# The order of score products and transposes in an attention and expert layer

## The diff under test

The four score products of a tile are issued back to back. The transposes of the other tile follow in a pair (groups 0 and 1), and the other two groups are set between later work. In the first part of the step, `places` and `turn_xn2` move ahead of the third group and of `weigh`. Only TensorE's list changes.

```diff
                         scores(b, half, par, 0, k)
                     if k == 0 and has(-2):
                         project(b - 2)
-                    if k < 3 and has(-1):
-                        turn_probs(b - 1, 1, k)
+                if has(-1):
+                    turn_probs(b - 1, 1, 0)
+                    turn_probs(b - 1, 1, 1)
                 if starting(b):
                     turn_x(1)
                     query(1)
-                if has(-1):
-                    weigh(b - 1, earlier, 1 - par, range(0, 4))
-                    turn_probs(b - 1, 1, 3)
-                    weigh(b - 1, earlier, 1 - par, range(4, 6))
                 if has(-3):
                     places(b - 3, 1 - par)
                 if has(-2):
                     turn_xn2(b - 2, par)
-                for k in range(SB):
-                    if has(0):
+                if has(-1):
+                    turn_probs(b - 1, 1, 2)
+                    weigh(b - 1, earlier, 1 - par, range(0, 4))
+                    turn_probs(b - 1, 1, 3)
+                    weigh(b - 1, earlier, 1 - par, range(4, 6))
+                if has(0):
+                    for k in range(SB):
                         scores(b, half, par, 1, k)
-                        turn_probs(b, 0, k)
-                    if k == 1 and has(-2):
-                        logits(b - 2)
+                    turn_probs(b, 0, 0)
+                    turn_probs(b, 0, 1)
+                if has(-2):
+                    logits(b - 2)
                 if has(1) and not starting(b):
                     turn_x(b + 1)
+                if has(0):
+                    turn_probs(b, 0, 2)
                 if has(-1):
                     weigh(b - 1, earlier, 1 - par, range(6, 9))
+                if has(0):
+                    turn_probs(b, 0, 3)
                 if has(1) and not starting(b):
                     query(b + 1)
```

## The computation

```python
x = x + tanh(g_xattn) * xattn(ctx, ctx, layernorm(x))
x = x + tanh(g_ffn) * ffn(layernorm(x))
# xattn
probs = softmax((q @ Wq.T + bq) @ (ctx @ Wk.T).T * scale)
out = (probs @ (ctx @ Wv.T + bv)) @ Wo.T + bo
# ffn
logits = x @ router_w.T          # the best expert of each token
out = onehot-chosen expert(x * sigmoid(top logit)) + shared expert(x)
```

## Where the time went without the edit

| quantity | value |
| --- | --- |
| time, median of 3 runs | 416.22 us (416.07 to 416.66) |
| time of the profiled execution | 415.71 us |
| its span in the profile | 413.9 us |
| TensorE matmul (PE) busy | 381.0 us, 92% |
| TensorE weight load (PEld) busy | 291.4 us, 70% |
| VectorE (DVE) busy | 251.2 us, 61% |
| ScalarE (ACT) busy | 196.3 us, 47% |
| score products (L962) | 256 instructions, 110.9 us |
| transposes of probabilities (L972) | 416 instructions, 66.7 us |
| maxima of half a tile's scores (L639, DVE) | 64 instructions, mean 986 ns |

### Profiler output for the unedited kernel

How to read it: one execution, slowest core, us unless ns; L and a number is a source line. 1 busy time by engine, 2 the same in 40 slices (tenths; PEclk the granted TensorE clock), 3 DMA queues, 4 the chain that set the end, 5 groups by cost and what they waited for, 6 DMA issues and landing times. The chain is left out here.

```text
span 413.9 us, 8366 instructions
## 1 busy us (share of the span) xinstructions
PE 381.0 (92%) x2040; PEld 291.4 (70%) x2041; DVE 251.2 (61%) x862; ACT 196.3 (47%) x483; POOL 166.0 (40%) x285
## 2 busy tenths in 40 slices
PE   2779999999999999999999999989989999997865
PEld 2347787777877777877877777767768766664754
DVE  2526557767767767767767766555856644442455
ACT  1244544554564564564564464446545544443331
POOL 4201103354455455445445343435405555555400
PEclk9989999999999999999999999999999999999898
DMA  7920413514504505415405402030212222211164
GB/s 234 357 85 2 159 44 117 205 41 165 190 24 181 182 28 183 169 37 188 159 37 174 168 5 92 15 109 20 63 41 73 78 64 64 65 56 34 45 228 167
DMA packets 22171, 44.96 MB, mean 109 GB/s; under 512 B 3008, under 2 KB 14928, under 8 KB 22016
## 3 DMA queue, kind: packets, MB, share of 16 engines
q1 hardware_dynamic: 19744, 39.70, 29.3%
q0 software_dynamic: 2400, 4.94, 3.5%
HBM read 36.87 MB, written 7.76 MB: 108 GB/s over the span
## 5 line engine op out<-in xcount | busy, mean ns | idle before, releaser
L962 PE MATMUL ps_s<-ctx_raw,q_t 128*128 128x512 f32 (+2 forms) x256 | 110.9, 518 | 4.0 <-ACT probs L494 3.3
L986 PE MATMUL ps_o<-probs_t_all,ctx_rows_all 128*128 128x256 f32 (+1 forms) x416 | 99.2, 379 | 0.0
L986 PEld LDWEIGHTS ps_o<-probs_t_all,ctx_rows_all 128*128 128x128 f32 (+1 forms) x416 | 76.5, 190 | 12.0
L639 DVE TENSOR_REDUCE mx<-ps_s 128x1 f32<-128x768 f32 x64 | 63.1, 986 | 25.8 <-PE ps_s L962 25.2
L501 ACT ACTIVATE probs_t_all<-ps_t 128x512 f32<-128x512 f32 x64 | 38.2, 597 | 79.6 <-PE ps_t L972 79.6
L972 PEld LDWEIGHTS ps_t<-ident,probs 128*128 128x128 f32 (+1 forms) x416 | 52.3, 142 | 31.3 <-issue 24.2
L494 ACT ACTIVATE probs<-ps_s,neg_max 128x768 f32<-128x768 f32 x64 | 59.1, 926 | 30.1 <-DVE neg_max L642 30.1
L972 PE MATMUL ps_t<-ident,probs 128*128 128x128 f32 (+1 forms) x416 | 66.7, 274 | 0.2 <-ACT probs_t_all L501 0.2
L428 POOL DMA_INDIRECT sorted_x<-xs,row_new x32 | 33.0, 1032 | 54.6 <-DVE row_new L729 43.0
L591 ACT ACTIVATE ctx_raw<-ps_s 128x256 f32<-128x256 f32 x71 | 27.2, 384 | 57.2 <-PE ps_s L1126 57.1
L463 POOL DMA_INDIRECT token_y<-probs,number_out x39 | 38.3, 981 | 38.4 <-DVE numbers L887 17.3
(11 more groups left out here) (144 smaller groups left out, 580.1 us busy)
## 6 DMA issues: line engine op xcount, KB each, us to landing
ctx_raw<-ctx_t SPq DMA_DIRECT2D x16, 800.5 KB, 6.2
ctx_rows_all<-ctx_n SPq DMA_DIRECT2D x16, 768.0 KB
probs<-sorted_x SPq DMA_DIRECT2D x39, 64.5 KB, 1.8
w_raw<-expert_gu SPq DMA_DIRECT2D x8, 256.0 KB, 5.0
probs_t_all<-token_y SPq DMA_DIRECT2D x1, 2048.0 KB, 7.9
out<-X SPq DMA_DIRECT2D x8, 256.0 KB, 2.1
X<-x SPq DMA_DIRECT2D x1, 1792.0 KB, 12.9
token_y<-probs,number_out POOLq DMA_INDIRECT x39
```

The source lines that it names most:

```text
L639: dve.tensor_reduce(mx[:, t, k:k + 1], ps_s[:, 2 * BANK * k:2 * BANK * k + hi - lo], AX.X, ALU.max, negate=True).then_inc(S["max_part"], 1)
L962: pe.matmul(ps_s[:, k * BANK:k * BANK + cols.stop - cols.start], q_t[par][:, t * 128:(t + 1) * 128], ctx_raw[par][:, cols], start=True, st ...
L986: last = pe.matmul(ps_o[:, 0:T * 128], ctx_rows[par][0:n, c, :], probs_t[par][0:n, c, :, :].rearrange("p t q -> p (t q)"), start=(c == 0), ...
```

## Measured

Slower: a run takes 17.0% more time than it did.

The changed kernel takes 486.66 us (median of 4 runs, 484.57 to 488.65); the kernel before took 416.14 us beside it. The ratio is 1.170, 95% interval 1.164 to 1.176: slower by 70 us. The profiled execution took 485.86 us, with a span of 483.9 us against 413.9.

A forecast was written before the change was run, and what follows sets the result against it. TensorE was taken to set the attention stage's time, so only new waits count: 15 waits of 2.4 us at turn_xn2 make 36 us, some 35 net, on 416 us, giving 451 us, range 441 to 460.

The forecast's parts named there:

- What bounds the kernel: Attention stage: TensorE, busy for all of 18.00 us at clock 1.00, sets the time; at best nothing is gained.
- The wait at `turn_xn2`: Each step: TensorE reaches turn_xn2 at about 4.1, normalize2 ends at 6.5; TensorE waits 2.4 us.
- First failed step: Attention stage: fourteen steps with products and one behind them pay the wait, 15 x 2.4 = 36 us, some 35 net.
- Second failed step: Behind the turn_xn2 wait: third transposes and exponentials are done before the second tile's products ask; nothing takes the loss back.

## Review

### Why the prediction was wrong

The direction and the main cause, a wait of TensorE for VectorE at `turn_xn2`, were forecast; the size was not: 451 us, 441 to 460, against 486.66 measured. That is 35 us of loss forecast, and 70 measured.

- **What bounds the kernel.** The prediction held that TensorE was busy without a gap in the attention stage, so that moving matmuls could gain nothing and only new waits would count. That nothing could be gained was right, and so was that waits decide; what a wait costs was not, as the next points show. With `turn_xn2`, `turn_x` and the query moved later, so that neither of the two new waits for VectorE arises, and the products left back to back, the kernel took 420.7 us, no less than the 416 us before.
- **The wait at `turn_xn2`, the main cause.** The prediction said that TensorE would reach `turn_xn2` some 2.5 us before VectorE, in its own unchanged order, had finished `normalize2`, 15 times 2.4 us. That was right: 15 waits, 37.4 us, 2.44 to 2.46 us in a typical step. With `turn_xn2` alone put back behind six chunks of `weigh`, the kernel took 434.4 us: 52 of the 70 us hang on this one place, the wait itself and what the clock did behind it.
- **First failed step: a lost microsecond was priced as a microsecond.** The forecast added 15 x 2.4 us to the old time, which takes it that all other work runs as before. It did not: behind most of these pauses (10 of 13) TensorE ran at a clock of 0.50, 1.2 instead of 2.4 GHz, and in one such step eight matmuls of `weigh` showed 3.52 us instead of 1.89. A step with a fall took about 21.0 us, one without 19.30. When the pause was filled with useless products, with everything else left as it was, the mean clock went from 0.949 to 0.987 and the kernel took 470.0 us, 16.6 us less. The Trainium skill, TensorE: Matmul & The Clock Gate, section HAM oscillation, tells of a matmul loop in which TensorE is throttled back in each wait for DMA, so that the work behind the wait starts at the lower clock. The trace agrees that half clock follows a pause, but the pause of 2.46 us is shorter than the waits of that example, and in this step the fall came only some 0.7 us after TensorE had gone on; the measurement decides. What sets the steps with a fall apart from those without stays open.
- **Second failed step: one wait was followed, and the step's second half was not.** The prediction said of what stands behind the first wait that it would be ready in time, and looked only at the exponentials and the products. Those were in time: the products show no new wait. But `turn_x`, the transposes ahead of the next query, waits for VectorE too: it may not go on until `tie`, an operation of the router's choice, has read the logits in PSUM, and VectorE copies a group of transposes before that. In the old order two score products and two groups of transposes stood between the logits and `turn_x`, 2.40 us from issue to issue (131.56 to 133.96 in the kernel before); now nothing does, and TensorE came too early here as well: 0.89 us, 13 times, or about 1.0 us in each step from issue to issue. Moving `turn_x` and the query later, on top of `turn_xn2`, took the time from 434.4 to 420.7 us: 13.7 us.
- **The sum.** Forecast 416 + 35 = 451 us. The two terms left out, 16.6 us for the clock and 13.7 us for the second wait, make it 481 us. Most of the remaining 5 us lie in the first wait itself, which costs about 2.6 us from one issue to the next (192.20 to 194.82). Fifteen of them come to 39 us, against the 35 forecast: TensorE idles for 2.46 us of that, and the rest is the 0.17 us of the matmul before, which counts as busy.

### What to carry to other kernels

When work is reordered on an engine that has no gap, go through every wait of the moved instructions and of all that now come earlier, against the unchanged order of the engine that releases them, and do it for the whole loop body: the slack that an old order had doesn't show as a wait in the profile before. Price a new pause of TensorE with what the clock may do behind it, not only by its own length; more busy time for the same instructions, together with the clock row, is the sign to look for. And if a wait can't be avoided, an operation that is ready belongs ahead of the one that waits: here `turn_xn2` behind six chunks of `weigh` no longer waited, and ahead of them it cost 52 us.

### What the runs showed of the hardware that was not expected

- A pause of about 2.45 us, repeated in each step, was followed by a stretch at half clock in 10 of 13 steps, and by none in the other 3, with the same instructions around it, transposes on both sides. Each fall made its step about 1.6 us longer (20.92 us on average against 19.30). Pauses of 0.89 us, once in each step, let the clock stand: with `turn_xn2` alone put back, which kept only those and a short wait of 0.22 us, the mean clock was 0.986, like the kernel before.
- Useless products in the pause made the kernel 16.6 us faster (486.7 to 470.0 us), with the mean clock up from 0.949 to 0.987: 11 products took 2.6 us in each step that TensorE would have lost anyway.
